# A graph network on one core: second graph's scores moved one step sooner, three products moved to another PSUM bank

## What was changed

The scores of graph 1 of group p are issued in step t, directly behind those of graph 0, and no longer at the head of step t + 1. Bank 3, where they land, was also that of the transposed outputs, the spread reciprocals and the output projection; these three go to bank 1, which they share with the scores of graph 2, the queries and the gate product `ps_gin`. ACT copies `ghn` (bank 2) ahead of the spread reciprocals. The waits follow the banks.

```diff
-        ps_outT, ps_spread, ps_wo = (bank[3],) * 3
+        ps_outT, ps_spread, ps_wo = (bank[1],) * 3
...
                 copy_probT(3)
+                if has(l):
+                    groups(act, ghn_full, l)
+                    groups(act, rg_made, l - 1)
+                    nc.scalar.activation(ghn[:, :], ps_ghn, ACT.Identity,
+                                         bias=vec[:, V_HH + 2:V_HH + 3]).then_inc(ghn_made, 1)
                 if has(t):
                     groups(act, spread_full, t)
                     groups(act, wo_full, t - 1)
                     nc.scalar.activation(aT[:, :], ps_spread, ACT.Copy).then_inc(spread_made, 1)
                 if has(l):
-                    groups(act, ghn_full, l)
-                    groups(act, rg_made, l - 1)
-                    nc.scalar.activation(ghn[:, :], ps_ghn, ACT.Identity,
-                                         bias=vec[:, V_HH + 2:V_HH + 3]).then_inc(ghn_made, 1)
...
                     if b == 1:
                         groups(pe, ghn_made, g - 2)
-                        groups(pe, x2_made, g - 1)
+                        groups(pe, edge_added, g - 1, G)
                     if b == 2:
...
                         groups(pe, aT_made, g - 1)
+                        groups(pe, x2_made, g - 1)
...
                     values(t)
                     hidden(p)
-                scores(t, 1, q)
                 if opening:
...
                 scores(p, 0, 1 - q)
+                scores(p, 1, 1 - q)
                 weigh(2)
                 weigh(3)
...
-                    groups(pe, edge_added, t, G)
+                    groups(pe, x2_made, t)
+                    groups(pe, out_made, t - 2)
                     groups(pe, cand_made, l - 1)
                     three(ps_gin, W_IN1, n_parts, True, False)
```

## What the kernel has to compute

```python
h = jnp.maximum(_layernorm(x), 0.0)
x = x + _L0_gnn_ref(h, adj, adj, W_q, W_k, W_v, W_e, W_o)
#   scores = q k^T / sqrt(HD) + edge * W_e[h];  masked where adj == 0
#   attn = softmax(scores);  out = (attn @ v) @ W_o.T
h = jnp.maximum(_layernorm(x), 0.0)
x = x + _L1_gnn_ref(h, adj, ...)
#   conv1 (1 tap) -> bn -> relu -> conv2 (17 taps) -> bn -> relu(h + xc)
#   A = exp(-dist) * mask;  x_nmp = A @ relu(x @ w_msg.T + b_msg)
#   GRU gates r, z, n from concat(x_conv, x_nmp) and x
```

## Baseline

| What | Value |
|---|---|
| Time, median of 3 (lowest to highest) | 637.11 us (636.43 to 639.14) |
| The profiled execution's own time | 639.96 us |
| Its span in the trace | 638.2 us |
| TensorE (PE) busy | 575.8 us, 90% |
| VectorE (DVE) busy | 466.8 us, 73% |
| ScalarE (ACT) busy | 478.9 us, 75% |
| GpSimd (POOL) busy | 475.0 us, 74% |
| Mean granted TensorE clock | 0.958 |

### Profiler output for the unedited kernel

How to read it: one execution, slowest core, us unless ns; L and a number is a source line. 1 busy time by engine, 2 the same in 40 slices (tenths; PEclk the granted TensorE clock), 3 DMA queues, 4 the chain that set the end, 5 groups by cost and what they waited for, 6 DMA issues and landing times. The chain is left out here.

```text
span 638.2 us, 14923 instructions
## 1 busy us (share of the span) xinstructions
PE 575.8 (90%) x4922; PEld 509.2 (80%) x4922; DVE 466.8 (73%) x964; ACT 478.9 (75%) x1550; POOL 475.0 (74%) x342
## 2 busy tenths in 40 slices
PE   2572799999999999999999999999999999989883
PEld 1452688898989898888889898989888898979682
DVE  2581568887888888788878788887878887875522
ACT  2465386978889696969787897969697978869431
POOL 5948069797979798888969797978889697962233
PEclk9758589999999999999999999999999999999997
DMA  6929163553729182735446281917264453600000
GB/s 186 209 65 189 34 169 65 149 102 124 144 68 196 33 203 60 174 73 160 91 133 126 95 168 33 228 35 193 54 179 85 137 93 107 142 17 19 2 18 16
DMA packets 51532, 69.85 MB, mean 109 GB/s; under 512 B 4537, under 2 KB 38992, under 8 KB 47280
## 3 DMA queue, kind: packets, MB, share of 16 engines
q1 hardware_dynamic: 51504, 69.50, 44.8%
HBM read 48.32 MB, written 20.97 MB: 109 GB/s over the span
## 5 line engine op out<-in xcount | busy, mean ns | idle before, releaser
L533 ACT ACTIVATE prob<-prob,minus_max 128x128 f32<-128x128 f32 x512 | 198.2, 396 | 23.8 <-DVE minus_max L777 23.8
L412 POOL TENSOR_TENSOR prob<-prob,neg 128x1024 f32<-128x1024 f32 x64 | 158.0, 2468 | 5.0
L408 POOL TENSOR_TENSOR prob<-adj_t,we 128x1024 f32<-128x1024 f32 x64 | 124.1, 1940 | 22.4 <-PE ps_t L1058 17.7
L533 ACT ACTIVATION_READ_ACCUMULATOR prob<-prob,minus_max 128x1 f32 x512 | 100.0, 195 | 0.0
L1018 PE MATMUL ps<-h_hi,w_hi 128*128 128x256 f32 (+1 forms) x272 | 81.9, 301 | 6.0 <-POOL h_lo L422 6.0
L777 DVE TENSOR_REDUCE minus_max<-prob 128x8 f32<-128x1024 f32 x64 | 77.7, 1214 | 1.1
L735 DVE TENSOR_TENSOR prob<-ps_s,prob 128x1024 f32<-128x1024 f32 x48 | 57.8, 1203 | 27.8 <-PE ps_s L978 27.7
L1018 PE MATMUL ps<-h_hi,w_lo 128*128 128x256 f32 (+1 forms) x272 | 78.0, 287 | 0.0
L1018 PE MATMUL ps<-h_lo,w_hi 128*128 128x256 f32 (+1 forms) x272 | 77.9, 287 | 0.0
L1058 PE MATMUL ps_t<-ident,prob 128*128 128x128 f32 x512 | 69.0, 278 | 2.0 <-ACT probT L544 2.0
L544 ACT ACTIVATE probT<-ps_t 128x512 f32<-128x512 f32 x128 | 69.0, 596 | 0.1
(11 more groups left out here) (195 smaller groups left out, 1591.1 us busy)
## 6 DMA issues: line engine op xcount, KB each, us to landing
Q<-qk_dram SPq DMA_DIRECT2D x64, 256.0 KB, 4.7
qk_dram<-q_split SPq DMA_DIRECT2D x16, 512.0 KB, 2.8
qk_dram<-k_split SPq DMA_DIRECT2D x16, 512.0 KB, 3.5
K<-qk_dram SPq DMA_DIRECT2D x32, 256.0 KB, 7.0
K<-qk_dram SPq DMA_DIRECT2D x64, 128.0 KB, 7.8
xt<-in_x_dram SPq DMA_DIRECT2D x16, 256.0 KB, 3.5
adj_t<-in_adj_dram SPq DMA_DIRECT2D x16, 256.0 KB, 2.8
xr<-in_x_dram SPq DMA_DIRECT2D x16, 256.0 KB, 2.8
```

Of the source, the lines that this page charges most:

```text
L408: gp.tensor_tensor(prob[:, b], adj_t[:, parity, b].unsqueeze(1).broadcast_to([P, H, P]), we[:, :].unsqueeze(2).broadcast_to([P, H, P]), AL ...
L412: gp.tensor_tensor(prob[:, b], prob[:, b], neg[:, b].unsqueeze(1).broadcast_to([P, H, P]), ALU.add).then_inc(edge_made, 1)
L533: last = nc.scalar.activation(prob[:, b, h], prob[:, b, h], ACT.Exp, bias=minus_max[:, b, h:h + 1], accum_out=sums[:, b, h:h + 1])
```

## On the chip

New time over old: 1.0104, so slower.

| | Before | After |
|---|---|---|
| Time, median (lowest to highest) | 636.77 us (636.33 to 639.14), 4 runs | 644.02 us (642.85 to 644.57), 4 runs |
| The profiled execution: its time, its span | 639.96 us, 638.2 us | 642.85 us, 641.1 us |
| PE busy | 575.8 us, 90% | 573.5 us, 89% |
| One step in the middle of the run | 34.89 us | 35.33 us |
| Mean granted TensorE clock | 0.958 | 0.964 |

The ratio after to before is 1.0104, 95% interval 1.0074 to 1.0133: the change makes the kernel 1.0% slower.

A forecast was written before the change was run, and what follows sets the result against it. PE was taken to bound the kernel mid-run, except at the head of a step. 0.53 us more in about 14 steps is 7.4 us, or 644.5 us; less one for opening and slack, 643.5 us, range 638.5 to 646.5.

The forecast's parts named there:

- The old place is filler: Head of a step: removing the block only lengthens PE's idle stretches; `conv1` and the odd taps start no sooner.
- The new place costs its length: Behind graph 0's scores PE has no gap: the 0.59 us block starts later work about 0.55 us later, 0.53 us a step.
- Nobody uses the earliness: DVE's addition of the scores starts at 325.83 in its own order, with no idle time for scores started at 323.56.
- The bank moves are neutral: Projection read by 317.21, `ps_gin` first written at 318.47: the new wait has 1.26 us of slack, and both move together.
- The gates behind the insertion count too: Attention product, pair taps, output projection and gates start about 0.55 us later; DVE's chain, waiting for the pair taps, moves too.
- The way to the other side: Step's head: `conv1`, projections, odd taps come forward 0.28 us or more, insertion hidden; about 633 us; faster by over 0.5%: 0.09.

## Afterwards

### Why the prediction was right

**The main cause.** TensorE is the limit in every step from the odd taps to the transposes that open the next step; only from there to the next odd taps does it wait for the other engines, and the profile lists no other wait of it in the middle of the run. The change takes a block of eight score matmuls out of this waiting stretch, where it was free, and puts it into the full one, where it costs 0.45 us in each step. The step went from 34.89 to 35.33 us, and the time from 636.77 to 644.02 us. Two runs of the kernel before, each with one more set of scores and no order, bank or wait changed, show both halves (the kernel before took 639.20 us beside them). With the second set at the old place the time was 638.03 us and the step 34.88 us, as before. With it at the new place they were 644.96 us and 35.36 us.

**The old place is filler: right.** The prediction said that taking the block out would only lengthen the idle times in front of `conv1` and of the odd taps, and that both would start no sooner. The wait in front of `conv1` took it all, from 0.15 to 0.74 us; that in front of the odd taps stayed, 0.28 and 0.30 us. `conv1` starts 3.11 us behind the step's first matmul before and after. The odd taps start 7.52 us behind it, against 7.56 us with the scores in their old place and all banks as in the change.

**The new place costs its length: right in kind, the size was too large.** The prediction read 0.59 us from one set's spacing, had the work behind it start 0.55 us later, and added up 0.53 us a step, without saying how it came from the one to the other. The trace after has 1.04 us for two adjoining sets, 0.45 us more than for one: the eight matmuls are cheaper beside a like set. Alone between full 128-row matmuls they cost 0.77 us (with the scores behind the output projection). Its 14 steps at 0.53 us, less one microsecond, gave 6.4 us; the 13 steps between the opening and the end grew by 5.8 us, 0.44 us each. Against the trace of the kernel that has the new banks, waits and ScalarE order but the scores at their old place (34.87 us a step), the 13 steps are 459.35 - 453.29 = 6.1 us longer, of a 6.5 us longer span; 0.36 us more lies in the opening. The medians differ by 7.25 us. The traces do not account for the last 0.8 to 1.5 us; it is less than the 2.8 us over which the four runs of the kernel before scatter. That the forecast of 643.5 us came within 0.5 us of the 644.02 us is in part luck: with the measured 0.44 us its own sum (14 steps less one microsecond) gives about 642.3 us.

**Nobody uses the earliness: right.** DVE adds these scores in its own order, behind the low half of hT, before and after the change, without idle time in front: at 325.83 us before and 325.63 us after, 4.57 and 4.54 us behind the step's first matmul.

**The bank moves are neutral: right.** With the new banks, waits and ScalarE order, but the scores at their old place, the kernel took 637.34 us, a ratio to before of 0.9984 (0.9962 to 1.0005). The wait of the gate product for the projection's reader keeps 1.28 us of slack, close to the 1.26 us forecast.

**The gates behind the insertion count too: shown, after a detour.** The prediction had everything behind the new place start later. A finer account stood against it: VectorE's chain hangs from the end of the pair taps, so work inserted behind them might be nearly free. With the early scores behind the output projection, which stands behind the pair taps, the kernel took 651.28 us, worse than the change itself. In that trace an operation of VectorE on the z gate also took 1.54 us in place of 0.43 us, beside a product on GpSimd. With VectorE's z operations moved to the next step, in this kernel and in the kernel before alike, the same insertion still cost 9.9 us (651.06 against 641.15 us), 0.80 us a step for 0.77 us of TensorE's time. The finer account fell.

**The way to the other side** (PE's own order limiting the step's head, so that `conv1` and the odd taps come forward) did not come about: the odd taps still wait 0.30 us for GpSimd, as late behind the step's first matmul as before.

### What to carry to other kernels

Before moving work on the busiest engine, find the stretch in which it waits for others: a block there is free, and the same block a few microseconds earlier costs its full length, even if its result is then ready sooner. Ask who consumes the result and whether that engine was idle for it; if not, earliness is worth nothing. A duplicate of the block, at the old place and at the new, prices both places before anything is rewired. It prices the block beside a like one, though: at the new place the second set cost 0.45 us, and alone between other matmuls the same set cost 0.77 us.

### What the runs showed of the hardware

The same eight matmuls of 64 rows took up 0.45 us next to a like set, 0.59 us by the spacing to the attention product, and 0.77 us alone between full 128-row matmuls, where 0.18 us of it appears as a later start (0.98 us from the projection's start to theirs, against 0.80 us from the projection's start to the gates' in the changed kernel).

A VectorE operation on SBUF of 0.43 us took 1.54 us when it started 0.01 us behind a GpSimd `tensor_tensor` of 1.27 us. In the changed kernel VectorE's small operations run first and GpSimd starts among them. There it is GpSimd's that is long, 1.66 us, and the VectorE ones take 0.43 us:

```profile
322.50 0.43 DVE L897 TENSOR_SCALAR late<-late 128x512 f32<-128x512 f32 x1
322.83 0.43 DVE L898 TENSOR_SCALAR late<-late 128x512 f32<-128x512 f32 x1
```

```profile
322.72 1.66 POOL L471 TENSOR_TENSOR late<-ghn,late 128x512 f32<-128x512 f32 x1 [2.65 <-issue]
```

With VectorE's two z operations moved to the next step in the kernel before, the same GpSimd product took 1.28 us, in place of 1.66 to 1.68 us there, and each z operation 0.42 us:

```profile
322.36 1.28 POOL L471 TENSOR_TENSOR late<-ghn,late 128x512 f32<-128x512 f32 x1 [2.64 <-issue]
```

So the overlap causes the lengthening. The Trainium skill, "Trainium Architecture — The Big Picture", section "What this means for kernel authors", says that VectorE and GpSimd contend for a shared port pair by an exclusive lock and not by a split of bandwidth. The traces agree in that one operation is lengthened and the other is not, and in the first case it is the one that starts second, by 1.11 us with 1.26 us of the other still to run. In the changed kernel GpSimd's product is lengthened by 0.39 us, and the VectorE operation under way ends 0.21 us behind its start, the next one 0.54 us behind it. The sizes fit a lock only roughly (GpSimd's lengths in a profile are rough), and that it is a lock is inferred.
